# Basis loads of six bases by sixteen row blocks, six in flight, and small loads on another queue

**Profiler page.** One profiled execution on the slowest core, in us unless ns is written; L12 is line 12 of the kernel. 1 busy time (PEld: TensorE's weight loads), 2 busy tenths in 40 slices (PEclk: granted clock), 3 DMA queues, 4 the chain that ended last, 5 costly groups with the idle time before them and its releaser, 6 DMA issues.

```text
span 2412.1 us, 36415 instructions
## 1 busy us (share of the span) xinstructions
PE 2200.1 (91%) x13669; PEld 1886.1 (78%) x13669; DVE 1638.5 (68%) x3599; ACT 1153.2 (48%) x1826; POOL 549.6 (23%) x402
## 2 busy tenths in 40 slices
PE   2678884899999999999999999999999999999999
PEld 1454443789988888998888999888899888877887
DVE  7989996548877646877754787765588775244234
ACT  4116668337773335775333777433477633322321
POOL 3400000016650003663000665100266400000000
PEclk9899996899999999999999999999999999999999
DMA  7699998211112202003101110320210231031023
GB/s 167 172 220 208 202 224 260 83 51 33 32 36 78 71 19 63 22 22 105 61 29 30 43 43 1 113 71 9 57 37 22 79 105 45 1 112 46 1 67 103
DMA packets 67182, 189.53 MB, mean 79 GB/s; under 512 B 6737, under 2 KB 7185, under 8 KB 66505
## 3 DMA queue, kind: packets, MB, share of 16 engines
q1 hardware_dynamic: 63318, 180.50, 28.0%
q10 hardware_dynamic: 3699, 6.76, 0.9%
HBM read 155.15 MB, written 32.07 MB: 78 GB/s over the span
## 4 chain that ended last, share of the span: by engine, by line
PE 70%; DVE 11%; issue 6%; ACT 6%; DVEq 3%; DMA 3%; SPq 1%; POOL 0%; ACTq 0%
PE PS L1039 10%; PE PS L1067 9%; PE PS L958 6%; PE PS L960 6%; PE PS L959 6%; PE PS L1053 6%; PE PS L944 5%; PE PS L948 4%; PE PS L945 4%; PE PS L1195 4%; PE PS L1205 4%; DVE chunk_hot L1660 2%; DVEq L1696 2%; ACT prob L1423 1%; PE PS L879 1%
## 5 line engine op out<-in xcount | busy, mean ns | idle before, releaser
L785 POOL TENSOR_SCALAR prob<-prob,inv_den 125x1000 f32<-125x1000 f32 x160 | 444.5, 2778 | 0.0
L773 POOL TENSOR_TENSOR rstd<-var_eps,neg_half 125x2 f32<-125x2 f32 x45 | 33.4, 743 | 954.6 <-DVE var_eps L1584 954.6
L1423 ACT ACTIVATE prob<-prob,neg_max 125x1254 f32<-125x1254 f32 x160 | 215.4, 1346 | 56.8 <-DVE neg_max L1916 56.6
L1911 DVE CUSTOM_DVE_ANT_0 prob<-PS,sbias 125x1254 f32<-125x1254 f32 x160 | 233.1, 1457 | 9.8 <-issue 7.1
L1067 PE MATMUL PS<-pT_hi,v_hi 125*128 125x250 f32 x800 | 236.1, 295 | 0.0
L1930 DVE TENSOR_TENSOR pT_lo<-PS,pT_hi 125x1000 fp32r<-125x1000 f32 x160 | 191.1, 1195 | 50.7 <-ACT pT_hi L1440 50.7
L1067 PE MATMUL PS<-pT_lo,v_hi 125*128 125x250 f32 x800 | 224.1, 280 | 0.0
L1067 PE MATMUL PS<-pT_hi,v_lo 125*128 125x250 f32 x800 | 222.4, 278 | 0.0
L1053 PE MATMUL PS<-ident,prob 125*125 125x125 f32 x1600 | 201.1, 273 | 5.6 <-DVE pT_lo L1933 5.6
L1053 PEld LDWEIGHTS PS<-ident,prob 125*125 125x125 f32 x1600 | 195.5, 188 | 12.7 <-issue 7.6
L1438 ACT ACTIVATE pT_hi<-PS 125x1000 fp32r<-125x1000 f32 x160 | 161.8, 1011 | 81.4 <-PE PS L1053 81.4
(11 more groups left out here) (329 smaller groups left out, 5725.2 us busy)
## 6 DMA issues: line engine op xcount, KB each, us to landing
basis_t<-in_L_gnn_basis_dram SPq DMA_DIRECT2D x32, 1920.0 KB, 16.0
sbias<-score_bias SPq DMA_DIRECT2D x40, 548.6 KB
adj<-adj SPq DMA_DIRECT2D x20, 546.9 KB
w_lo_raw<-in_L_gnn_m_w_dram SPq DMA_DIRECT2D x8, 1024.0 KB, 6.8
score_bias<-cnt SPq DMA_DIRECT2D x10, 548.6 KB
adj<-count_t SPq DMA_DIRECT2D x10, 546.9 KB
xc<-x_lat SPq DMA_DIRECT2D x12, 448.0 KB
x_first<-x_lat SPq DMA_DIRECT2D x10, 448.0 KB
```

Of the source, the lines that this page charges most:

```text
L785: pool.tensor_scalar(prob[u % 3][:, 0:SPLIT], prob[u % 3][:, 0:SPLIT], inv_den[0:T, u % 4:u % 4 + 1], None, ALU.mult)\
L1423: act.activation(prob[u % 3][:], prob[u % 3][:], ACT.Exp, bias=neg_max[0:T, u % 4:u % 4 + 1], accum_out=den[0:T, u % 4:u % 4 + 1]).then_in ...
L1911: v.tensor_tensor_reduce(prob[u % 3][:].rearrange("p (j s) -> p j s", j=3), PS[0:T, 0:3, 0:SB], sbias[p % 2][a][:].rearrange("p (j s) -> p ...
```

**Starting point.**

| | before |
|---|---|
| time, median of 3 | 2405.82 us (2404.52 to 2407.23) |
| profiled execution, its own time | 2413.9 us |
| its span in the profile | 2412.1 us |
| PE busy | 2200.1 us (91%) |
| DVE busy | 1638.5 us (68%) |
| ACT busy | 1153.2 us (48%) |
| bytes moved by DMA | 189.53 MB |
| basis loads | 32, each 1920.0 KB, median 16.0 us from issue to landing |

**Computes.**

```python
# R = 2 relations, B = 30 bases, H = 512; once per relational layer (two layers)
def rgcn_gate_layer(x, row, col, edge_type, basis, att, gate_w, root, bias):
    w = jnp.einsum('rb,bio->rio', att, basis)      # basis: 30 x 512 x 512 float32
    ...
    for r in range(2):
        gate = jax.nn.sigmoid(x_j @ gate_w[r, :, 0])
        msgs.append(gate[:, None] * x_j @ w[r])
    msg = jnp.where((edge_type == 0)[:, None], msgs[0], msgs[1])
    agg = jax.ops.segment_sum(msg, row, num_segments=x.shape[0])
    return agg + x @ root + bias
```

**Change tried.** Each basis load covers 6 bases by 64 rows (16 row blocks of 4 rows) on 96 partitions, 8 KB in one piece per partition, instead of 30 bases by 4 row blocks on 120 partitions with 8 rows each. Five such loads make up a group of 64 rows, and a load has four matmuls, one for each of the 4 rows of a block, each to its own quarter of the PSUM bank. The ring has six buffers of 768 KB instead of three of 1920 KB. There are 80 loads, with four matmuls each, instead of 64 turns of four matmuls. Five are multiplied ahead of the sort (4 turns before), 25 in the sort (18), 49 in the counting (37), one after it (5). The small loads (`fw`, `fb`, `rows_all`) move from SP's queue, where they stood behind three basis loads, to ACT's, behind the loads of `x`. The layout of `rel_w` changes, so that a relation's weights are loaded in eight pieces instead of one.

```diff
-    QL = 8
+    GROUP_B, GROUP_I = 6, 16
+    NBG = B // GROUP_B
+    GP = GROUP_B * GROUP_I
+    GR = 4 * GROUP_I
+    RING = 6
...
-        basis_t = [m(f"basis_t{i}", [4 * B, QL, D]) for i in range(3)]
+        basis_t = [m(f"basis_t{i}", [GP, 4, D]) for i in range(RING)]
...
-        STEPS_FIRST = 2 * QL
-        QUADS_SORT = [b for b in range(SORT_BATCHES) if b % 10]
-        QUADS_COUNT = [n for n in range(NG) if n % 8 in (1, 4, 7)]
+        LOADS_FIRST = NBG
+        LOADS_SORT = [2 if b % 4 == 1 else 1 for b in range(SORT_BATCHES)]
+        LOADS_COUNT = [n % 2 for n in range(NG)]
...
             def load_r(l, n):
-                w = rel_w[l, :, n, :, :] if n < R else (root1, root2)[l].rearrange("(c p) d -> p c d", p=128)
-                sp.dma_start(wr_raw[n][:], w).then_inc(w_in[n].sem, 16)
+                if n == R:
+                    sp.dma_start(wr_raw[n][:], (root1, root2)[l].rearrange("(c p) d -> p c d", p=128)).then_inc(rel_in[n], 16)
+                else:
+                    for k in range(D // GR):
+                        p0 = GR * (k % 2)
+                        sp.dma_start(wr_raw[n][p0:p0 + GR, k // 2, :],
+                                     rel_w[l, k, :, :].rearrange("(j r i) d -> r i j d", j=4, r=R)[n]).then_inc(rel_in[n], 16)
...
             def load_bases(n):
-                l, q0 = divmod(n * QL, Q)
-                if n >= 3:
-                    sp.wait_ge(basis_used, n - 2)
-                rows = (basis1, basis2)[l].rearrange("b (i q k t) d -> (b i) q k t d", i=4, k=4, t=4)
-                t = q0 % 16 // 4
-                sp.dma_start(basis_t[n % 3][:].rearrange("p (k t) d -> p k t d", k=4),
-                             rows[:, q0 // 16, :, t:t + 2, :]).then_inc(basis_in[n % 3], 16)
+                group, g = divmod(n, NBG)
+                l, k = divmod(group, NW // 2)
+                if n >= RING:
+                    sp.wait_ge(basis_used, n - RING + 1)
+                rows = (basis1, basis2)[l].rearrange("(b g) a d -> g b a d", g=NBG)[g][:, GR * k:GR * (k + 1), :]
+                sp.dma_start(basis_t[n % RING][:], rows.rearrange("b (i j) d -> i b (j d)", j=4)).then_inc(basis_in[n % RING], 16)
...
-            for n in range(3):
+            for n in range(NL):
                 load_bases(n)
-            sp.dma_start(fw1[:], f_w1).then_inc(fw_in, 16)
...
-            for n in range(3, NL):
-                load_bases(n)
-                if n == 6:
+                if n == 2 * NBG:
...
-                if n == NL - 6:
+                if n == NL - 3 * NBG:
...
-                if t == max(QUADS_BIAS - 1, 0):
+                if t == max(LOADS_BIAS - 1, 0):
                     sp.wait_ge(basis_used, NL)
                     load_mods(0, ((s1_w, s1_b), (b1_w, b1_b)))
                     load_w(0, wv, wv_raw, 1)
                     load_x(1, x_second)
                     load_bv(0)
...
-            def relation_steps(first, count):
+            def relation_loads(first, count):
...
+                for load in range(first, first + count):
+                    n, g = divmod(load, NBG)
+                    if g == 0 and n >= 2:
                         pe.wait_ge(basis_out, n - 1)
...
+                    pe.wait_ge(basis_in[load % RING], 16 * (load // RING + 1))
+                    for j in range(4):
+                        mm = pe.matmul(PS[32 * j:32 * (j + 1), 6 + n % 2, :],
+                                       att_z[n // (NW // 2)][:, g, :, :].rearrange("p r i -> p (r i)"),
+                                       basis_t[load % RING][:, j, :], start=(g == 0), stop=(g == NBG - 1))
+                    mm.then_inc(basis_used, 1)
...
             for p in range(NP):
                 for r0, r1 in ROWS:
                     act.dma_start(x0[p][r0:r1, :, :], pair_rows(x_in, p)[r0:r1, :, :])\
                         .then_inc(x_loaded[p].sem, 16)
+            act.dma_start(fw1[:], f_w1).then_inc(fw_in, 16)
+            act.dma_start(fw2[:], f_w2).then_inc(fw_in, 16)
...
+            for b, a in enumerate((bk, bq, m_b1)):
+                act.dma_start(rows_all[LAYERS * H * b:LAYERS * H * (b + 1), :],
+                             a.rearrange("l (c p) -> (l c) p", p=128)).then_inc(fw_in, 16)
```

More of the change, by code:

```diff
@@ L43, in gnn_kernel @@
     R, B = att1.shape
-    QL = 8
+    GROUP_B, GROUP_I = 6, 16
+    NBG = B // GROUP_B
+    assert NBG * GROUP_B == B
+    GP = GROUP_B * GROUP_I
+    GR = 4 * GROUP_I
+    RING = 6
     SORT_BATCH = 8
-    Q = D // 4
     ctx = ExitStack()
@@ L267, in gnn_kernel @@
         m = Map(SCRATCH + 4 * 4 * 4 * D)
-        basis_t = [m(f"basis_t{i}", [4 * B, QL, D]) for i in range(3)]
+        basis_t = [m(f"basis_t{i}", [GP, 4, D]) for i in range(RING)]
         assert m.at <= TOP
         m = Map(TOP)
-        att_z = [m(f"att_z{l}", [4 * B, 24 + 32]) for l in range(2)]
-        att_rows = [m(f"att_rows{l}", [4 * B, R]) for l in range(2)]
-        row_of = m("row_of", [4 * B, 4])
+        att_z = [m(f"att_z{l}", [GP, NBG, R, GROUP_I]) for l in range(2)]
+        att_rows = [m(f"att_rows{l}", [GP, R, NBG]) for l in range(2)]
+        row_of = m("row_of", [GP, GROUP_I])
         m = Map(COUNT_END)
@@ L382, in gnn_kernel @@
         (edge_pads, own_ready, prefix_ps, pos_ready, sort_hot, sort_used, sort_ps, phase, sin_done,
-         z1_ps, z1_exp, silu_done, z2_ps, cond_hi, cond_ready, basis_out, basis_used, att_zeroed,
+         z1_ps, z1_exp, silu_done, z2_ps, cond_hi, cond_ready, basis_out, basis_used, row_of_ready,
          x_sums, x_var, x_scaled, h0_ready, count_zero) = map(plain, (
@@ L386, in gnn_kernel @@
              "sin_done", "z1_ps", "z1_exp", "silu_done", "z2_ps", "cond_hi", "cond_ready",
-             "basis_out", "basis_used", "att_zeroed", "x_sums", "x_var",
+             "basis_out", "basis_used", "row_of_ready", "x_sums", "x_var",
              "x_scaled", "h0_ready", "count_zero"))
-        basis_in = [plain(f"basis_in{i}") for i in range(3)]
+        basis_in = [plain(f"basis_in{i}") for i in range(RING)]
+        rel_in = [plain(f"rel_in{n}") for n in range(R + 1)]
         w_stored = [plain(f"w_stored{i}") for i in range(4)]
@@ L459, in gnn_kernel @@
         SORT_BATCHES = -(-EC // SORT_BATCH)
-        STEPS_FIRST = 2 * QL
-        QUADS_SORT = [b for b in range(SORT_BATCHES) if b % 10]
-        QUADS_COUNT = [n for n in range(NG) if n % 8 in (1, 4, 7)]
+        LOADS_FIRST = NBG
+        LOADS_SORT = [2 if b % 4 == 1 else 1 for b in range(SORT_BATCHES)]
+        LOADS_COUNT = [n % 2 for n in range(NG)]
         ROWS = ((0, 112), (112, T))
         CH = ((0, 418), (418, 416), (834, 416))
-        NW = 2 * (Q // 16)
-        NL = 2 * (Q // QL)
+        NW = 2 * (D // GR)
+        NL = NW * NBG
         SPLIT_AT = (3, 5, 7)
         AGG_BANK, GATE_BANK, TERM_BANK, TURN_BANK = (5, 0), 1, 2, 6
-        QUADS_BIAS = (16 * NW - STEPS_FIRST) // 4 - len(QUADS_SORT) - len(QUADS_COUNT)
-        assert 0 <= QUADS_BIAS <= NT
-        rel_w = rel_w.rearrange("l a b d -> l (a b) d").rearrange("l (q r i) d -> l q r i d", r=R, i=4)
+        LOADS_BIAS = NL - LOADS_FIRST - sum(LOADS_SORT) - sum(LOADS_COUNT)
+        assert 0 <= LOADS_BIAS <= NT
+        rel_w = rel_w.rearrange("l a b d -> (l a b) d").rearrange("(l n m) d -> l n m d", l=2, m=128)
         def pair_rows(a, p):
@@ L529, in _ @@
+                l, k = divmod(group, NW // 2)
[3 more added lines that the diff above has]
+                sp.dma_start(basis_t[n % RING][:], rows.rearrange("b (i j) d -> i b (j d)", j=4)).then_inc(basis_in[n % RING], 16)
             for l, att in enumerate((att1, att2)):
                 for r in range(R):
-                    sp.dma_start(att_rows[l][:, r:r + 1],
-                                 att[r, :].rearrange("(b a) -> b a", a=1).unsqueeze(1).to_broadcast([B, 4, 1]))\
-                        .then_inc(att_in, 16)
@@ L534, in _ @@
-            for n in range(3):
+                    sp.dma_start(att_rows[l][:, r, :],
+                                 att[r, :].rearrange("(b g) -> b g", g=NBG).unsqueeze(0)
+                                 .to_broadcast([GROUP_I, GROUP_B, NBG])).then_inc(att_in, 16)
+            for n in range(NL):
                 load_bases(n)
-            sp.dma_start(fw1[:], f_w1).then_inc(fw_in, 16)
-            sp.dma_start(fw2[:], f_w2).then_inc(fw_in, 16)
-            sp.dma_start(fb[:, 0:1], f_b1.rearrange("(p a) -> p a", a=1)).then_inc(fw_in, 16)
@@ L539, in _ @@
[L539 to L546, removed]
@@ L691, in _ @@
             pool.memset(typ_i[:, EF:EC], 0).then_inc(edge_pads, 1)
-            for l in range(2):
-                pool.memset(att_z[l][:], 0.0).then_inc(att_zeroed, 1)
             pool.memset(pool_slot[:], 0.0)
@@ L716, in attention_blocks @@
             def attention_blocks():
-                pool.wait_ge(att_zeroed, 3)
+                pool.wait_ge(row_of_ready, 1)
                 pool.wait_ge(att_in, 16 * 2 * R)
@@ L721, in attention_blocks @@
                     for r in range(R):
```

(79 more changed lines are left out.)

**Forecast.** Only the setup, the first 430 us, was to move, with PE, DVE and DMA nearly full in places; PE bounds the blocks behind. 10 + 9 - 5 = 14 us less, and a little for finer loads: 2390 us, range 2375 to 2404.

**Outcome.** Run time stayed within half a per cent, down by 0.24%.

The changed kernel took 2399.89 us (median of 15 runs, 2395.15 to 2406.78) against 2406.71 us for the kernel before (15 runs, 2402.39 to 2409.75): ratio 0.9976, 95% interval 0.9967 to 0.9985, so about 6.8 us less. The forecast was 2390 us.

A forecast was written before the change was run, and what follows sets the result against it.

The forecast's parts named there:

- the largest term: Start of the setup: small loads arriving earlier on ACT's queue were to take away about 10 us.
- The start: Start of the setup: small loads some 15 us earlier, so DVE's standstill of 9.96 us goes; about 10 us less.
- The sort and the counting: Middle of the setup: 16 us more PE work, and loads due earlier with DMA nearly full; 5 us charged for both.
- feared DMA: Sort and counting: all but one load must arrive before counting ends, DMA already at 0.98; within the 5 us charged.
- The end of the setup: ACT stands behind two stores of counts, 11.40 and 7.99 us; one such wait should remain, about 9 us less.
- The blocks behind the setup: Behind the first 430 us: same instructions, bound by PE, so no change in time.
- a little for finer loads: Setup: a small unsized gain added to the 14 us to reach 2390 us.
- The strongest way to the other side: Setup: 96 partitions draw less bandwidth than 120, 63 MB cost some 25 us more, about 2417 us; slower given 0.12.

**Why the prediction was right in part, and 10 us too low.**

The change made the kernel 6.8 us faster (2406.71 to 2399.89, ratio 0.9976); 2390 us was forecast. The direction was right and so was the largest term. **The main cause of the gain is the early arrival of the small loads; the main cause of its smallness is that the last stage gives about half of it back.** With the small loads on ACT's queue and nothing else changed, the kernel took 2393.62 us (ratio 0.9950); with the whole change but one tile of counts loaded ahead of the weights' pieces it took 2394.16 and 2393.81 us. With the small loads put back into SP's queue, behind six of the new basis loads, it took 2402.59 us, and the small loads still landed at 36.8 us instead of 46: the new basis loads alone bring them early as well, and the two parts do not add up. Places in the kernel before are told from a second trace of it; the first was 8 us longer (span 2412.1 against 2404.2 us), by one POOL product that took 13.47 instead of 2.86 us.

**The start: 10 us forecast, 11 found.** PE's first transpose had waited for the small loads until 46 us; it now runs at 27. The sort's first product moves from 56.92 to 45.21 us, and the first scores of the attention from 516.93 to 505.70. The forecast priced DVE's idle time, 9.96 us, which fell to 0.55. That was near, though it left out the second half of the mechanism: PE's early products also lead, through ACT, to two instructions of POOL (a product and a memset of 10.54 us) during which DVE stands. They had to come earlier as well, or the gain would have ended there; they did, and the sort resumes behind them at 65.90 instead of 76.94 us. The Trainium skill, page "GPSIMD Engine Reference", section "Specifications", says that POOL shares its SBUF interfaces with VectorE, with contention for some kinds of DVE instructions. The traces agree: a DVE instruction of 0.36 us lasted 10.66 us across the memset. Of the 19 us by which the loads come earlier only 11 count: PE then waits 1.40 us for ACT and 5.20 us for DVE's first batch, and POOL's product, whose input was there at 43.06 us, ended only at 51.76, 2.7 us after DVE had filled both its buffers. With the small loads at 36.8 us the first scores came only 1.5 us later.

**The sort and the counting: 5 us charged, about 1 found.** From the sort's resumption to the first count product it is 84.6 us before and 84.7 after; the counting takes 195.6 and 196.8 us. The 16 us of extra PE work fit in: no wait of PE for bases is left (3.7 us in the whole setup before), and in the counting DVE, full before and after, sets the pace. The forecast also feared DMA, at 0.98 of its time in one stretch. DMA at 0.98 was busy, but hardly anyone waited for it: with the old loads and the early start PE waited 3.5 us for bases in the whole setup. So once the small loads come early by ACT's queue, the new shape of the loads buys nothing in time: the first scores come at 505.57 us with the old one and at 505.70 with the new. It did make DMA cheaper (217 GB/s at a share of 0.79, against 206 at 0.93 before, both at 200 to 250 us), on an engine that was not the limit.

**The end of the setup: 9 us forecast, 1.5 found.** This step failed. The forecast read two rows of the chain, stores of 11.40 and 7.99 us, as time in which ACT stands. A row of the chain is the length of a piece of work that ended late, and ACT worked through most of it on other tiles (it was busy for 43.6 of the 50 us from 350 to 400 before, and for 46.2 after): its wait for those stores was 4.8 us in all before (3.9 in the second trace), and is 3.5 after. From the first turned counts to the first block it took 58.95 us before and 57.5 after.

**The blocks behind the setup: nothing charged, about 6 us found.** This step failed too. It was said that behind the setup the same instructions run. They don't, in the last stage: the new layout of the scratch weights turns two loads into sixteen, and in SP's queue the third tile of counts stands behind them. Issuing those and the load beside them takes 11.0 us instead of 1.3, ACT gets the counts late, and PE waits 2.7 us (3.2 in a second trace). With the counts issued first the wait is gone, and the medians differ by 5.8 us (2399.96 of 24 runs, 2394.17 of 10), the means by 5.1. That is more than the wait, and part of the rest goes with PE's clock: in both traces of the changed kernel it falls from 2.4 to 1.2 GHz for a while, in one right at the wait (granted clock 0.91 over the 40 us around it), in both some 80 us later (0.94 over 60 us, 0.91 over 20), where PE has a wait of 1.83 us in every kernel; in the traces with the order changed it stays at 2.4 GHz there. The Trainium skill, page "TensorE: Matmul & The Clock Gate", section "The HAM clock gate", has the clock follow how busy PE has lately been; the traces fit that, but the wait alone does not decide: one run with a wait of 3.1 us kept the full clock behind it. From the first scores of the attention to the end that run's trace has 1891.0 us, the five without the wait 1885.7 to 1887.3, the two of the changed kernel 1893.0 and 1893.5. So some 4 us go with the wait and some 2 with the clock; what lowers the clock in one run and not in another stays open.

In sum: 11 - 1 + 1.5 - 6 = 5.5 us (the two traces are 5.0 apart), against 6.8 measured; the forecast had 14 and a little for finer loads. The strongest way to the other side, that loads on 96 partitions draw less bandwidth and cost 25 us, is refuted by the rates at 200 to 250 us: the new loads moved more per share of DMA time, not less.

**What to carry to other kernels.**

Before a wait is priced, look for the engine that idles: the list of waits says how long ACT stood for its stores (4.8 us), the chain only which work ended late (11.40 and 7.99 us). A change of a scratch layout is paid for where the scratch is read, so every later load that it cuts up has to be counted, with what stands behind it in the same queue. And when a change has several parts, time each alone: here nine small loads moved to another queue were worth more (ratio 0.9950) than the whole (0.9976).

**What the runs showed of the hardware.**

DVE and POOL held each other up. A POOL product of 16 by 1250 took 2.83 and 2.86 us in the two traces in which DVE stood in one instruction beside it for its whole length, and 6.67 to 9.06 us in the five in which it became ready while DVE issued instructions of 0.27 to 0.37 us without a pause; in these five it ended 2.7 us after the last of them. A DVE instruction of 0.36 us lasted 10.66 us beside a POOL memset of 10.54. In one trace of the kernel before the same product took 13.47 us, beside two DVE instructions of 10.83 and 2.90 us; why is not shown, and 9 us of difference between two executions of one kernel hung on it. SP took 0.34 us to issue a load of 1 MB as one transfer and about 0.65 us for each piece of 128 KB (5.37 us for eight), so eight pieces cost it some 15 times as much.
